# A kernel of linear attention and routed experts: keys transposed at the step's end, the output product moved between past state and results, the head copies moved ahead of the last square

## What was changed

The transposition of the keys of chunk g + 2 moves from the middle of step g to its end, behind the turn; ScalarE copies these keys out at the start of the following step. The output product of chunk g - 1 moves from behind the values to the place between the two halves of the heads of chunk g, except at the first chunk of a sequence and at the last chunk of the first seven. VectorE's addition of that product to the result moves ahead of the division of the heads. ScalarE copies the turned heads of chunk g in step g itself, ahead of the last of its four squares, in the sequences that have fills; in the last sequence they are still copied at the start of the next step. The order of the PSUM banks follows, and two of GpSimd's waits are on other products.

```diff
--- before.py
+++ after.py
@@ -298,6 +298,8 @@
                 if c == 0 and g > 0:
                     yield ("O", g - 1)
                 yield from uses_N(g)
+                if c > 0 and not (c == CB - 1 and more):
+                    yield ("O", g - 1)
                 if c == CB - 1 and more:
                     yield from uses_norm(G, 0)
                     yield from uses_fills(G, 1)
@@ -316,12 +318,8 @@
                     yield from uses_x(G + (c == 5))
                 if c == 6 and more:
                     yield ("VC", b + 1)
-                if c > 0:
-                    yield ("O", g - 1)
                 if g + 1 < C:
                     yield from uses_D(g + 1)
-                if g + 2 < C:
-                    yield from uses_KT(g + 2)
                 if c == 0:
                     yield from uses_S(g + 1)
                 if c < CB - 2:
@@ -335,6 +333,8 @@
                     if c % 2 == 0:
                         yield from uses_logits(G)
                 yield from uses_T(g)
+                if g + 2 < C:
+                    yield from uses_KT(g + 2)
             yield ("tile",)
             yield ("O", C - 1)
 
@@ -530,9 +530,9 @@
                 if n == 0:
                     pool.wait_ge(a_N, 2 * step + 1)
                 if n == 1:
+                    pool.wait_ge(a_N, 2 * step + 2)
+                if n == 2:
                     pool.wait_ge(a_V, min(2 * (step + 2) + 2, 2 * C))
-                if n == 2:
-                    pool.wait_ge(a_O, step)
                 if n == 3:
                     pool.wait_ge(a_D, 2 * (step + 1) + 2)
                 if n == 4:
@@ -725,7 +725,10 @@
                 b, c = g // CB, g % CB
                 G, more = NCP * (b + 1) + c // 2, b < B - 1
                 if c > 0:
-                    heads_out(g - 1)
+                    if not more:
+                        heads_out(g - 1)
+                    if g + 1 < C:
+                        keys_out(g + 1)
                 if c == CB - 1 and more:
                     if b < B - 2:
                         normalise(CB * (b + 2))
@@ -747,8 +750,6 @@
                 if c == rank_at(b):
                     act.wait_ge(s_mm, b + 1)
                     act.activation(mm[:], mm[:], ACT.Exp).then_inc(s_exp, 1)
-                if g + 2 < C:
-                    keys_out(g + 2)
                 if c + 3 < CB:
                     scale_q(b, c + 3)
                 if c == 5 and b < B - 2:
@@ -760,8 +761,10 @@
                     normalise(CB * (b + 1) + n)
                     normalise(CB * (b + 1) + n + 1)
                 if more:
-                    for f in range(4):
+                    for f in range(3):
                         square(G, 4 * (c % 2) + f)
+                    heads_out(g)
+                    square(G, 4 * (c % 2) + 3)
                 if b == B - 1 and c in (5, 6):
                     if c == 5:
                         act.wait_ge(a_N, 2 * (g - 1) + 2)
@@ -1156,6 +1159,8 @@
                 G, more = NCP * (b + 1) + c // 2, b < B - 1
                 if c == 0 and g > 0:
                     attended(g - 1)
+                if c > 0 and not (c == CB - 1 and more):
+                    attended(g - 1)
                 heads(g)
                 if c == CB - 1 and more:
                     for f in range(4, 8):
@@ -1172,8 +1177,6 @@
                     x_lo(G)
                 if c == 5 and more:
                     x_lo(G + 1)
-                if c > 0:
-                    attended(g - 1)
                 if g + 1 < C:
                     state(g + 1)
                 if c == 6 and more:
@@ -1384,12 +1387,11 @@
                                              qs[halves(par), j, p, w], start=True, stop=True)
                 last.then_inc(a_S, 1)
 
-            def heads_from(g):
+            def at_(g, hg, par, t, i):
+                return pbank("N", g, hg, par)[halves(t ^ par), V1 * i:V1 * i + V1]
+
+            def past(g):
                 b, c = g // CB, g % CB
-
-                def at_(hg, par, t, i):
-                    return pbank("N", g, hg, par)[halves(t ^ par), V1 * i:V1 * i + V1]
-
                 for hg in range(2):
                     for par in range(2):
                         wait_bank(pe, "N", g, hg, par)
@@ -1406,9 +1408,11 @@
                                 continue
                             for par in range(2):
                                 j, w = tokens(g, t)
-                                last = pe.matmul(at_(hg, par, t, i), qs[halves(par), j, 4 * hg + i, w],
+                                last = pe.matmul(at_(g, hg, par, t, i), qs[halves(par), j, 4 * hg + i, w],
                                                  st[halves(par), (2 * c + t) % 4, 4 * hg + i, :], start=False, stop=False)
                     last.then_inc(a_I, 1)
+
+            def results(g):
                 pe.wait_ge(e_A, 2 * g + 2)
                 pe.wait_ge(e_v, 2 * g + 2)
                 for hg in range(2):
@@ -1417,7 +1421,7 @@
                         for t in range(2):
                             for par in range(2):
                                 r = halves(t)
-                                last = pe.matmul(at_(hg, par, t, i), A[r, g % 2, par, 4 * hg + i, :], vaug[r, g % 2, par, 4 * hg + i, :],
+                                last = pe.matmul(at_(g, hg, par, t, i), A[r, g % 2, par, 4 * hg + i, :], vaug[r, g % 2, par, 4 * hg + i, :],
                                                  start=False, stop=(i == 3))
                     last.then_inc(a_N, 1)
 
@@ -1487,7 +1491,10 @@
                 G, more = NCP * (b + 1) + c // 2, b < B - 1
                 if c == 0 and g > 0:
                     project(g - 1)
-                heads_from(g)
+                past(g)
+                if c > 0 and not (c == CB - 1 and more):
+                    project(g - 1)
+                results(g)
                 if c == CB - 1 and more:
                     norms(G, 0)
                     for f in range(4, 8):
@@ -1507,12 +1514,8 @@
                     transpose_x(G + (c == 5))
                 if c == 6 and more:
                     sums(b + 1)
-                if c > 0:
-                    project(g - 1)
                 if g + 1 < C:
                     outer(g + 1)
-                if g + 2 < C:
-                    keys(g + 2)
                 if c == 0:
                     scores(g + 1)
                 if c < CB - 2:
@@ -1527,6 +1530,8 @@
                     if c % 2 == 0:
                         logits(G)
                 turn(g)
+                if g + 2 < C:
+                    keys(g + 2)
             wait_bank(pe, "tile")
             pe.wait_ge(f_xt[0], 16)
             for h in range(2):
```

## The computation

```python
x = L0_attn_X                                  # (8, 1024, 128)
xn = layernorm(x)
# attention, per sequence: q, k, v = xn @ W.T in 16 heads of 64
qn, kn = max norm of q, max norm of k          # over a head
q, k = q / qn, k / kn
kv = cumsum(k[..., :, None] * v[..., None, :])
num = cumsum(v) + einsum('bhnd,bhnde->bhne', q, kv)
den = arange(1, n + 1) + einsum('bhnd,bhnd->bhn', q, cumsum(k))
attn = (num / den) as (n, 1024) @ Wo.T + bo
# experts: the two highest of 8 softmax scores, renormalised
expert_out = (silu(xn @ gate[e]) * (xn @ up[e])) @ down[e]
out = x + attn + sum over the two experts of weight * expert_out
```

## Baseline

| quantity | value |
|---|---|
| device time, three runs | 1237.39, 1239.43, 1242.34 us |
| median | 1239.43 us |
| span of the profiled execution, from its records | 1242.8 us |
| TensorE matmul busy | 1160.1 us (93% of the span) |
| VectorE busy | 898.1 us (72%) |
| ScalarE busy | 716.8 us (58%) |
| GpSimd busy | 322.8 us (26%) |
| chain that ended last, by engine | PE 81%, DVE 10%, issue 3% |

### Profiler output for the unedited kernel

How to read it: one execution, slowest core, us unless ns; L and a number is a source line. 1 busy time by engine, 2 the same in 40 slices (tenths; PEclk the granted TensorE clock), 3 DMA queues, 4 the chain that set the end, 5 groups by cost and what they waited for, 6 DMA issues and landing times.

```text
span 1242.8 us, 58424 instructions
## 1 busy us (share of the span) xinstructions
PE 1160.1 (93%) x24428; PEld 1034.6 (83%) x24429; DVE 898.1 (72%) x2511; ACT 716.8 (58%) x1700; POOL 322.8 (26%) x459
## 2 busy tenths in 40 slices
PE   6899999999999999999999999999997999999990
PEld 5688888878887888788888878887887999999990
DVE  6888778877887787788878878877883444444445
ACT  5576566646765665656466656656553555555550
POOL 4000111111111111111111111132472555545551
PEclk9999999999999999999999999999997999999995
DMA  7000000000000000000000000001235777777788
GB/s 245 1 4 6 12 12 12 14 12 12 15 12 12 12 17 12 12 12 13 14 12 15 12 12 15 14 21 54 61 105 184 263 266 272 261 270 265 261 299 338
DMA packets 58759, 107.56 MB, mean 87 GB/s; under 512 B 8944, under 2 KB 29552, under 8 KB 58544
## 3 DMA queue, kind: packets, MB, share of 16 engines
q1 hardware_dynamic: 48096, 81.09, 18.9%
q0 software_dynamic: 9152, 19.06, 4.7%
q10 hardware_dynamic: 1296, 4.19, 0.8%
HBM read 28.67 MB, written 24.45 MB: 43 GB/s over the span
## 4 chain that ended last, share of the span: by engine, by line
PE 81%; DVE 10%; issue 3%; POOL 2%; DMA 2%; ACT 1%; SPq 0%; DVEq 0%; POOLq 0%; ACTq 0%
PE bank L1283 12%; PE bank L1285 10%; PE bank L1284 10%; PE bank L1457 8%; PE bank L1569 7%; PE bank L1383 6%; PE bank L1435 5%; PE bank L1322 4%; PE bank L1420 4%; PE bank L1409 4%; PE bank L1369 3%; PE bank L1446 2%; DVE qs L871 2%; PE bank L1401 2%; POOL sorted_tokens L570 1%
## 5 line engine op out<-in xcount | busy, mean ns | idle before, releaser
L515 POOL COPY xn<-meta 128x2 f32<-128x2 f32 x128 | 26.7, 209 | 657.5 <-PE bank L1420 292.8
L1240 DVE TENSOR_TENSOR aT<-bank,aT 128x256 f32<-128x256 f32 (+1 forms) x213 | 90.2, 423 | 146.0 <-ACT aT L786 140.9
L615 POOL DMA_INDIRECT expert_rows<-yt,wdi x142 | 137.3, 967 | 142.5 <-ACT yt L792 120.3
L659 ACT ACTIVATE kn<-bank 128x512 f32<-128x512 f32 x128 | 69.5, 595 | 145.5 <-PE bank L1369 145.5
L1283 PE MATMUL bank<-xTh,Wh 128*128 128x256 f32 x512 | 152.5, 298 | 0.6 <-DVE xs L865 0.6
L677 ACT ACTIVATE qs<-qs,cvec 128x128 f32<-128x128 f32 x480 | 146.1, 394 | 0.2 <-DVE cvec L920 0.2
L1284 PE MATMUL bank<-xTh,Wl 128*128 128x256 f32 x512 | 145.7, 285 | 0.0
L1285 PE MATMUL bank<-xTl,Wh 128*128 128x256 f32 x512 | 145.6, 284 | 0.0
L1283 PEld LDWEIGHTS bank<-xTh,Wh 128*128 128x128 f32 x512 | 98.6, 193 | 47.8 <-issue 44.7
L519 POOL DMA_INDIRECT sorted_tokens<-xn,slot x128 | 124.8, 975 | 52.1 <-POOL xn L515 49.8
L1283 PE MATMUL bank<-xtTh,cw 128*128 128x256 f32 (+1 forms) x426 | 132.3, 311 | 2.1 <-issue 1.8
(11 more groups left out here) (216 smaller groups left out, 2683.7 us busy)
## 6 DMA issues: line engine op xcount, KB each, us to landing
cw<-guh SPq DMA_DIRECT2D x71, 352.0 KB
cw<-gul SPq DMA_DIRECT2D x71, 352.0 KB
xt<-sorted_tokens SPq DMA_DIRECT2D x71, 132.0 KB, 2.2
er<-expert_rows SPq DMA_DIRECT2D x15, 512.0 KB, 7.0
xa<-in_x SPq DMA_DIRECT2D x8, 512.0 KB, 10.4
out<-xa ACTq DMA_DIRECT2D x7, 512.0 KB, 5.8
gu<-in_gate_up_w SPq DMA_DIRECT2D x8, 352.0 KB, 3.4
expert_rows<-yt,wdi POOLq DMA_INDIRECT x142, 2.3
```

What stands on the lines that cost most here:

```text
L615: pool.indirect_dma_start(ys_d, bass.IndirectOffsetOnAxis(ap=wdi[:, q:q + 1], axis=0), yt[:, q, :], None).then_inc(f_sc[q], 16)
L1240: last = dve.tensor_tensor(a_, bank[1 + FT * s + t][0:k, W:2 * W], a_, ALU.mult)
```

## Timing with the edit

Change in run time: +1.1%.

The changed kernel takes 1254.8 us (median of four runs, 1250.44 to 1257.69), the kernel before 1240.4 us beside it. The ratio is 1.0112 with a 95% interval of 1.0085 to 1.0139, so it is about 14 us slower. The profiled execution spans 1252.9 us, against 1242.8: 10.1 us of the 14 are seen in the traces.

The account below looks back on a forecast made before the run. The prediction took TensorE to bound the attention loop. Its terms, 11 + 5 + 2 - 4 - 10, summed to about 4 us slower: 1243 us, with a range of 1226 to 1260 us.

Parts of the forecast that it names:

- TensorE bounds the loop; the change can only add or take away waits: Attention loop: TensorE busy 104.2 of 109 us in one sequence; no product removed, so only waits can go or come.
- The outer products lose cover and wait for the heads' banks: 11 us: Four steps per sequence that transpose x, seven sequences: 0.4 us of waiting for the heads' banks each, 11 us slower.
- The product waits for the copied heads: 5 us: Output product at its new place: no slack after the copy of the turned heads, which VectorE pushes back; 5 us slower.
- The pauses in the result products shrink by 7 us, the norms' wait at c = 7 by 3 us: Old waits: 7 of 11.9 us gained in the result products, 3 of 8.3 us before the norms of c = 7.
- The last sequence's final turns lose cover: 2 us: Last sequence: the two final turns lose the cover of the output product, 2 us slower.
- Overlap of the waits takes back 4 us: Over the new waits: their overlap takes back some 4 us.
- The strongest way to the other side: Attention loop: banks free in time, both old waits go almost wholly, 20 us together, about 1222 us; chance of faster 0.33.

## Looking back

### Why the forecast had the direction but not the size

The main cause is the output product's new place. With only that product put back behind the values, the changed kernel fell from 1254.8 to 1227.0 us. The other two parts of the change are a gain of about 13 us (1240.3 to 1227.0 us), which the product's cost of 28 us outweighs: 14 us slower. The largest piece of this cost, 17.9 us over the first seven sequences, is that TensorE waits for VectorE to finish dividing the heads, as the product no longer stands between the heads and the next products that need their banks.

The forecast was 1243 us, in a range of 1226 to 1260, on a sum of 4 us. The measured 1254.8 us is inside the range and slower, but the change costs 14 us. The direction is in part luck, as large errors on both sides cancel: the sum had nothing for the gain of about 13 us from keys and copy, nothing for the product's own changes of shape, and too little for the waits for the heads' banks and for the last sequence. Step by step:

- *TensorE bounds the loop; the change can only add or take away waits.* The bound is right: 104.2 us busy of 109 before, 104.7 after. "Only waits" was the step that failed. The order also sets how long a busy TensorE takes for the same products. With the keys between outer products and scores, the shapes change 64*64, 64*128, 64*64; behind the turn, turn and keys stand together, and outer products and scores too. In a step with c = 3 these four pieces lost 0.35 us, and the keys moved alone made the kernel 9.5 us faster (1231.0 us). No term of the forecast stood for it. The product, 128*128 and formerly beside the values of the same shape, now splits the 64*64 heads and adds two changes, so before and after have as many; from start to start, past state, product, results and values together take 0.33 us more in such a step than with the product put back (0.10, 0.10, 0.06 and 0.07). The Trainium skill, "TensorEngine Tiling (Array Packing)", section "Key Properties", says that a switch of the tiling mode drains TensorE; the traces agree, with 0.35 us for the two switches that the keys save and 0.33 us for the two that the product adds.
- *The outer products lose cover and wait for the heads' banks: 11 us.* The mechanism was right, the size too small. The listed waits are 10.6 us, near the forecast, but in three steps per sequence (c = 2, 4 and 5, 0.45 us at a time) and not in four, as the product does not move at the first chunk. The whole wait is larger. Against the kernel with the product put back, the time from the start of the outer products to the start of what follows grew by 17.9 us over the first seven sequences: 0.65 us in these three steps, and 0.30 us in those with c = 1 and 3, where the waits' view shows nothing. There the scores come next, and it is they that need the bank which VectorE reads last. In one step with c = 3 of the changed kernel:

```profile
337.24 1.16 PE L1439 MATMUL bank<-vaug,kn 64*64 64x65 f32 x64
...
337.57 0.88 DVE L948 TENSOR_TENSOR num<-bank,rden 64x256 f32<-64x256 f32 x2
...
338.50 1.16 PE L1386 MATMUL bank<-qs,ks 64*64 64x64 f32 x64
```

The division ends at 338.45 and the scores start at 338.50, 1.26 us behind the outer products' start instead of 0.99 with the product put back; in all 14 steps with c = 1 and 3 they start 0.05 to 0.06 us behind the division's end. The view misses this because it takes idle time from the modelled end of a product, and the outer products' last 64*64 product, 0.2 us long by its record, hides most of it. With the transposition of x moved behind the outer products, 0.6 us of the listed waits were left, but a step became only 0.2 us shorter, as the transposition then waited in its turn: a wait moved from one product to the next is mostly not won.
- *The product waits for the copied heads: 5 us.* It didn't: 0.4 us, none of it for the copy. In a step with c = 4 of the changed kernel the copy ended at 345.64, 1.84 us behind the turn's start, and the product began at 346.29, 2.49 us behind it. The forecast counted the keys ahead of the heads and still found no slack, as it left the copy where it ended before, 2.44 us behind the turn's start; ahead of the last square it comes 0.6 us earlier. With the product moved alone, both keys and early copy taken away, this wait was 21.2 us and the kernel took 1287.5 us. Which of the two it takes was not run.
- *The pauses in the result products shrink by 7 us, the norms' wait at c = 7 by 3 us.* About right. The result products' pauses fell from 11.9 to 0.2 us, but others grew; all unnamed pauses of TensorE in the attention loop fell from 16.8 us (11.9, 3.4, 0.8 and 0.7) to 10.8 us (3.0, 3.0, 2.8, 0.7, 0.7, 0.4 and 0.2), a gain of 6. With the product put back the result products' pauses were 13.1 us again, so it is the product between the heads that shortens them. The norms gave 2.2 us, but by the keys' move: with the keys moved alone they waited 5.3 us, with the product moved alone 8.3 us as before.
- *The last sequence's final turns lose cover: 2 us.* The term was right for the turns and missed the rest of the sequence. The two turns wait 5.0 instead of 3.2 us, as forecast, but the sequence as a whole grew by 8.3 us, from 83.0 to 91.3. With the product put back there alone it took 80.8 us, and the total fell by 4.8 us, to 1250.05 us. Without fills, the product (2.05 us) was the longest cover for VectorE in these steps. In the changed kernel the two longest unnamed pauses, 2.0 and 2.3 us, and the first of the two turns' waits, 2.1 us, also stand beside stretches of lower clock, as its windows show:

```profile
914.00:919.00 5.00, 4.71 (x110) 4.53 (x111) 1.97 (x6) 2.06 (x4) 3.21 (x4) 0.66 0.18 57
927.00:933.00 6.00, 3.75 (x67) 3.50 (x57) 3.00 (x4) 3.99 (x7) 4.70 (x7) 0.72 0.16 54
937.00:948.00 11.00, 7.18 (x184) 6.80 (x184) 7.78 (x19) 1.09 (x2) 2.98 (x5) 0.84 0.32 111
```

and the kernel before over 72 us of its last sequence:

```profile
862.00:934.00 72.00, 62.52 (x2144) 56.69 (x2135) 62.23 (x185) 38.17 (x87) 39.43 (x53) 1.00 0.28 83
```

The third number from the end is the granted clock, the mean of the stretch: 0.66, 0.72 and 0.84, against 1.00 before. The output product took 2.59, 2.78 and 3.34 us there instead of 2.05, 2.6 us more in all. How much of the 8.3 us is the lower clock was not measured. With the product moved alone the same sequence took 89.7 us, 6.7 us more than before, all of it at 1.00; 2.6 us of that were waits for the copied heads, which the changed kernel does not have.
- *Overlap of the waits takes back 4 us.* No run shows this term. What came back is 3.0 us behind the attention, 2.2 of them because the loop of tiles waited 0.9 instead of 3.1 us for its first rows.
- *The strongest way to the other side: the banks come free in time and the pauses vanish, 1222 us.* The banks didn't come free in time. A time near it (1227 us) came from a kernel without the product's move, for another reason.

The sum over the profiled executions, changed kernel less the one with the product put back: 20.5 us up to the last sequence, 10.1 us in it, and 2.8 us given back behind it, 27.8 in all. The starts of the products part the 20.5 us: 17.9 us between the outer products and what follows, the waits for the heads' banks; 11.8 us at past state, product, values and the transposition of x, where the product adds changes of shape; 10.1 us taken off at the results, whose unnamed pauses shrink; and about 1 us elsewhere.

### What to carry to other kernels

A product that fills the time in which another engine reads out a result is not free to move, however few waits the trace shows at its old place: ask what will stand between that result and the next user of its bank. When a change has several parts, price each part alone and then together: here keys and copy gained 13 us, the product cost 28 beside them, and alone it cost 47. On a TensorE that hardly idles, the order still had a price: try keeping products of one tile shape together. And compare the starts of the products as well as the listed waits: 10.6 us were listed where 17.9 us were lost.

### What the runs showed of the hardware

- TensorE's products took longer beside a change of tile shape. Two changes less in a step (64*128 keys moved beside the 64*128 turn) took 0.35 us off the same 160 matmuls and transpositions; two changes more (the 128*128 product between 64*64 heads) added 0.33 us. No run changed the shapes and nothing else.
- TensorE's unnamed pauses coincide with transfers of instructions: in the traces of before and after, a 16 KB packet of the instruction queue starts 1.0 to 2.2 us ahead of 30 of the 33 pauses between 62 and 935 us, 2.7 us ahead of one, and 0.36 and 0.14 us ahead of the two longest of the changed kernel, 2.02 and 2.25 us. Such packets come about every 5 us (173 in the kernel before). That a late transfer makes the pause was not tried.
- The granted clock fell to 0.50, the lower of its two levels (1.2 GHz), inside the loop behind single pauses of 2.0 and 2.3 us and a wait of 2.1 us (means of 0.66, 0.72 and 0.84 over 5, 6 and 11 us). It stayed at 1.00 through the last sequence of the kernel with the product moved alone, whose pauses and waits ahead of the final turn were up to 1.9 us.
